# A two-layer graph network on one core: counts as weights, narrow key tables, last groups set aside, and 64 more edge tiles counted

## What was changed

- Layer 0 counts 848 tiles instead of 784 (106 groups instead of 98) and gathers the others.
- A dense product had a block of node features as its weights and 128 columns of counts moving, two for each tile of nodes; now the counts are the weights and 256 feature columns move, one for each tile of nodes. Its result has destinations on the partitions, so ScalarE copies it out of PSUM and TensorE transposes it before VectorE adds it. The blocks of layer 0 have two PSUM banks in turn instead of one.
- Key tables of the first 302 counted tiles hold 4, 5 or 6 destinations for each tile of source nodes instead of 10, in smaller bins.
- The first two gathered groups of layer 0 and the first one of layer 1 are gathered last, and added to the sums of the counted part. In the last group of each layer every tile has a semaphore of its own.
- Checks of the windows are dealt out over every second slot.

```diff
-    HG = GB
+    HG = GB + 8
     HT = HG * KT
-    REGIONS = ((0, 184, 8), (184, 250, 6), (250, 362, 4), (362, 392, 3), (392, 470, 3), (470, 666, 2), (666, 784, 1))
+    REGIONS = ((0, 56, 8), (56, 112, 4), (112, 250, 2), (250, 302, 2), (302, 362, 4), (362, 392, 3), (392, 470, 3),
+               (470, 666, 2), (666, 784, 1), (784, HT, 1))
+    WIDTHS = ((0, 176, 4), (176, 250, 5), (250, 302, 6), (302, HT, WB))
-    DENSE = C * NA
+    DENSE = NA
+    ASIDE, ASIDE1 = 2, 1
+    order0 = list(range(HG + ASIDE, NG)) + list(range(HG, HG + ASIDE))
+    order1 = list(range(HG1 + ASIDE1, NG)) + list(range(HG1, HG1 + ASIDE1))
...
-                                              (0.72, 0.93, 0.215, 0.22, 0.4, 0.7), 2)
+                                              (0.72, 0.93, lambda t: 0.005 + 0.0214 * width_of[t], 0.32,
+                                               lambda t: 0.2 + 0.02 * width_of[t],
+                                               lambda t: 0.15 + 0.055 * width_of[t]), 2)
...
-                    ).then_inc(s_rows[b], 16)
+                    ).then_inc(s_last[k] if seq in (NR - 1, NR + NR1 - 1) else s_rows[b], 16)
...
-            for g in range(NR):
-                gather(g, HG + g, h0_rows, src_idx[:, HG + g])
+            for n, g in enumerate(order0):
+                gather(n, g, h0_rows, src_idx[:, g])
...
+            def stage_super(i, of, stage):
+                act.wait_ge(s_dense, i + 1)
+                if i >= 1:
+                    act.wait_ge(s_dturn, i)
+                nc.scalar.copy(stage, of[:, 0:D]).then_inc(s_staged, 1)
...
-                nc.tensor.matmul(bank[COUNT[n % 2]][:, 0:KEYS], e_node[:, t // NN % 2, t % NN], e_key[:, t % NE],
+                cols = NA * width_of[t]
+                nc.tensor.matmul(bank[COUNT[n % 2]][:, 0:cols], e_node[:, t // NN % 2, t % NN], e_key[:, t % NE, 0:cols],
                                  start=t == a, stop=t == z - 1).then_inc(s_count, 1)
...
-                mm = nc.tensor.matmul(bank[DENSED][:, c * WD:(c + 1) * WD], h[:, a, c * P:(c + 1) * P],
-                                      cnt[:, i % 2, a], start=a == 0, stop=a == NA - 1)
+                mm = nc.tensor.matmul(bank[DENSED[i % 2]][:, 0:D], cnt[:, i % 2, a], h[:, a], start=a == 0, stop=a == NA - 1)
...
-                mm = nc.tensor.matmul(bank[DENSED1][:, c * R * W1N:(c + 1) * R * W1N], h1_at[a][:, c * P:(c + 1) * P],
-                                      cnt1[:, a].rearrange("p r w -> p (r w)"), start=a == 0, stop=a == NA - 1)
+                mm = nc.tensor.matmul(bank[DENSED1][:, 0:D], cnt1[:, a].rearrange("p r w -> p (r w)"), h1_at[a],
+                                      start=a == 0, stop=a == NA - 1)
...
+            def turn_super(i, of, stage):
+                pe.wait_ge(s_staged, i + 1)
+                for c in range(C):
+                    last = nc.tensor.transpose(of[:, D + c * P:D + (c + 1) * P], stage[:, c * P:(c + 1) * P], ident[:])
+                last.then_inc(s_dturn, 1)
```

More of the change, by code:

```diff
@@ L73, in lay @@
                 elif may_tile:
+                    pe -= pe_tile(t)
+                    dve -= dve_tile(t) + (dve_bin(t) if t + 1 in bin_ends else 0.0)
                     t += 1
-                    pe -= pe_tile
-                    dve -= dve_tile + (dve_bin if t in bin_ends else 0.0)
                     if t == last_tile[k]:
@@ L156, in gnn_program @@
     bin_start = [a for a, _ in bins]
+    width_of = [w for a, z, w in WIDTHS for _ in range(a, z)]
+    assert all(width_of[a] == width_of[z - 1] for a, z in bins) and WIDTHS[-1][2] == WB
     def node_at(tile):
         return expected_node(tile * P, N, E)
-    HOTW = max(int(node_at(bin_start[supers[-1][0]])) + DRIFT + WD + 2,
+    ASIDE, ASIDE1 = 2, 1
+    JOINT = int(node_at(HT)) // P
+    order0 = list(range(HG + ASIDE, NG)) + list(range(HG, HG + ASIDE))
+    HOTW = max(int(node_at((HG + ASIDE - 1) * KT)) + DRIFT + W, int(node_at(bin_start[supers[-1][0]])) + DRIFT + WD + 2,
                (int(node_at(HT) + DRIFT + WB) // P + 1) * P)
@@ L202, in hot_ready, with ring_ready @@
             if i + 1 == NSUP or after - DRIFT >= P * (j + 1):
-                return -(-(dense_at[i] + 1) // KT)
+                return -(-(dense_at[i] + 3) // KT)
+    def ring_ready(j):
+        for r in range(1, NR - ASIDE):
+            if node_at((HG + ASIDE + r) * KT) - DRIFT >= P * (j + 1):
+                return PRE + r
+        return PRE + NR - ASIDE
     def tail_ready(j):
[L206 to L209, removed]
+        return PRE + NR if j == JOINT else ring_ready(j)
     def is_hot(j):
-        return P * j < node_at(HT) + DRIFT + WB
+        return j <= JOINT
     def is_tail(j):
-        return P * (j + 1) > node_at(HT) - DRIFT
+        return j >= JOINT
     plan = {}
-    for ready, j in sorted((hot_ready(j) if is_hot(j) else tail_ready(j), j) for j in range(NT)):
-        r = ready
+    for ready, j in sorted((tail_ready(j) if is_tail(j) else hot_ready(j), j) for j in range(NT)):
+        r = max(ready, CHECKED)
         while r in plan:
@@ L252, in evacuated_by, with staged_by, turned_by @@
         return bin_of[t] if t < HT + HT1 else NBIN + NBIN1
+    def staged_by(s):
+        return dense_done(s - 1) // DENSE
+    def turned_by(s):
+        return staged_by(s - 1)
     def supers_by(s):
-        return dense_done(s - 1) // DENSE
+        return turned_by(s - 1)
+    assert all(dense1_by[min(dense1_at[i] + 4, len(dense1_by) - 1)] <= (i + 1) * DENSE for i in range(NSUP1))
+    assert all(dense_by[min(dense_at[i] + 4, NSLOT - 1)] <= (i + 2) * DENSE for i in range(NSUP))
     assert evacuated_by(clear_at[-1] + 2) < supers[0][1] and counted(LATE - 1) == HT
-    merges = {tail_ready(j): j for j in range(NT) if is_hot(j) and is_tail(j)}
+    merges = {ring_ready(JOINT): JOINT}
+    assert [j for j in range(NT) if is_hot(j) and is_tail(j)] == [JOINT]
     freed = [(r, j) for r in range(ROUNDS) for j in ((merges[r],) if r in merges else ()) + (
@@ L274, in gnn_program @@
     NTB = len(type_bins)
-    type_bins = [(a, z) for a, z in type_bins if a <= (NG - 1) * KT + WHOLE]
-    first_bin = [sum(1 for a, _ in type_bins if a < g * KT) for g in range(NG + 1)]
-    CALM = HG1 + HOT1 + 2
+    bin_at = {a: n for n, (a, _) in enumerate(type_bins)}
+    bins_of = [[b for b in type_bins if b[0] // KT == g and b[0] <= (NG - 1) * KT + WHOLE] for g in order1]
+    type_bins = [b for some in bins_of for b in some]
+    first_bin = [sum(len(some) for some in bins_of[:r]) for r in range(NR1 + 1)]
     bin_bank, bin_former = [], []
-    for n, (a, _) in enumerate(type_bins):
-        bin_bank.append(n % 2 if a < CALM * KT else n % 4)
+    for n in range(len(type_bins)):
+        bin_bank.append(n % 2 if n < first_bin[HOT1 + 2] else n % 4)
         bin_former.append(max((i for i in range(n) if bin_bank[i] == bin_bank[n]), default=None))
+    LAST_BIN = len(type_bins) - 1
+    LAST_BANKS = (bin_bank[LAST_BIN], (bin_bank[LAST_BIN] + 1) % 4)
+    assert first_bin[NR1 - 1] == LAST_BIN
     def bin_needs(n):
+        if n >= first_bin[NR1 - ASIDE1]:
+            return 0
         top = int(node_at(type_bins[n][0]) + DRIFT + WS - 1) // P
@@ L289, in final_ready @@
     def final_ready(j):
-        for r in range(1, NR1):
-            if node_at((HG1 + r) * KT) - DRIFT >= P * (j + 1):
+        for r in range(1, NR1 - ASIDE1):
+            if node_at((HG1 + ASIDE1 + r) * KT) - DRIFT >= P * (j + 1):
                 return r
-        return NR1
+        return NR1 - ASIDE1
     JOIN = final_ready(0)
     finals = {}
-    for r, j in sorted((max(final_ready(j), 0 if j else HOT1 + 2), j) for j in range(NT)):
+    for r, j in sorted((final_ready(j) if j else NR1, j) for j in range(NT)):
         while r in finals:
@@ L305, in gnn_program, with typed_part @@
     ROUNDS1 = max(finals) + 2
-    assert final_order[0] == 1 and sorted(final_order[k] for k in range(NT) if final_order[k]) == [
+    assert final_order[0] == 1 and final_order[-1] == 0 and finals[NR1] == 0 and sorted(final_order[k] for k in range(NT) if final_order[k]) == [
         j for j in final_order if j]
[L309 to L315, removed]
+    def typed_part(r, q):
+        g, every = order1[r], []
+        for n in range(first_bin[r], first_bin[r + 1]):
+            a, z = type_bins[n][0] - g * KT, min(type_bins[n][1] - g * KT, tiles_of(g))
+            some = [(n, c, k, k == a, k == z - 1) for c in range(C) for k in range(a, z)]
+            every += sorted(some, key=lambda mm: (mm[2], mm[1])) if r == NR1 - 1 else some
         return every[len(every) * q // KT:len(every) * (q + 1) // KT]
@@ L322, in bins_after @@
             return []
-        return [n for n, c, _, _, last_one in typed_part(HG1 + r, q) if c == C - 1 and last_one]
+        return [n for n, c, _, _, last_one in typed_part(r, q) if c == C - 1 and last_one]
     def tiles_of(g):
@@ L328, in group_of @@
     def group_of(seq):
-        return HG + seq if seq < NR else HG1 + seq - NR
```

(98 more changed lines are left out.)

220 lines of the change are left out of this document (123 added, 97 removed).

## The program it belongs to

```python
h = relu(layernorm(x))
agg = segment_sum(h[src], dst, num_segments=6250)          # layer 0
x = x + relu((h + eps * h + agg) @ W1 + b1) @ W2 + b2
h = relu(layernorm(x))
hx = einsum('ni,rio->rno', h, weight)                      # layer 1, 8 relations
agg = segment_sum(hx[edge_type, src], dst, num_segments=6250)
x = x + agg * 0.5**0.5 + h_bias + (h @ loop_weight) * 0.5**0.5
```

## Baseline

| | before |
|---|---|
| time, median of 3 runs | 2851.9 us (2850.84 to 2852.31) |
| profiled execution: time, span | 2848.66 us, 2846.9 us |
| mean granted TensorE clock, share of full speed | 0.938 |
| TensorE matmul busy (share of the span) | 2446.0 us (86%) |
| GpSimd busy | 2086.6 us (73%) |
| ScalarE busy | 1438.6 us (51%) |
| VectorE busy | 1337.1 us (47%) |
| indirect DMAs issued by GpSimd | 2142, mean 959 ns |

### Its profile

One profiled execution on the slowest core, in us unless ns is written; L12 is line 12 of the kernel. 1 busy time (PEld: TensorE's weight loads), 2 busy tenths in 40 slices (PEclk: granted clock), 3 DMA queues, 4 the chain that ended last, 5 costly groups with the idle time before them and its releaser, 6 DMA issues.

```text
span 2846.9 us, 51844 instructions
## 1 busy us (share of the span) xinstructions
PE 2446.0 (86%) x17266; PEld 2229.8 (78%) x17266; DVE 1337.1 (47%) x3361; ACT 1438.6 (51%) x3278; POOL 2086.6 (73%) x2160
## 2 busy tenths in 40 slices
PE   2789999999999995779888798899899878888888
PEld 1568889999999994568778687788789767777777
DVE  7876666666677633442332533433432133333332
ACT  6775665554544314555454554554554444444443
POOL 4577777777777776777777777777777777777774
PEclk8799999999999997899999899999999989998999
DMA  8334444444444445433333333333343444444442
GB/s 247 103 111 116 121 123 122 129 129 124 127 132 124 119 132 181 128 102 108 108 108 108 106 112 108 112 113 110 108 116 112 121 113 117 117 115 117 120 117 80
DMA packets 162461, 342.70 MB, mean 120 GB/s; under 512 B 39627, under 2 KB 92809, under 8 KB 162194
## 3 DMA queue, kind: packets, MB, share of 16 engines
q0 software_dynamic: 102912, 280.90, 35.0%
q1 hardware_dynamic: 58604, 56.08, 6.2%
q10 hardware_dynamic: 678, 2.40, 0.3%
HBM read 311.95 MB, written 27.27 MB: 119 GB/s over the span
## 4 chain that ended last, share of the span: by engine, by line
POOL 32%; PE 15%; issue 11%; DVE 2%; DMA 1%; DVEq 1%; ACT 1%; ACTq 0%
POOL rows L784 32%; PE psum L1797 5%; PE psum L1836 4%; PE psum L1709 3%; DMA rows<-h_rows,src_idx 1%; PE psum L1672 1%; DVE big L1498 1%; PE psum L1825 1%; DVEq L1489 1%; ACT big L979 0%; DVE big L1336 0%; ACT onehot L935 0%; PE psum L1755 0%; DMA rest_rows<-x 0%; PE psum L1748 0%
## 5 line engine op out<-in xcount | busy, mean ns | idle before, releaser
L784 POOL DMA_INDIRECT rows<-h_rows,src_idx x2142 | 2055.0, 959 | 699.9 <-issue 641.4
L1797 PE MATMUL psum<-onehot,rows 128*128 128x128 f32 x5452 | 842.1, 299 | 247.9 <-DMA rows<-h_rows,src_idx 207.5
L1797 PEld LDWEIGHTS psum<-onehot,rows 128*128 128x128 f32 x5452 | 764.9, 210 | 312.0 <-DMA rows<-h_rows,src_idx 231.1
L935 ACT ACTIVATE onehot<-iota_p,typed 128x128 f32<-128x128 f32 x1368 | 418.0, 388 | 418.3 <-PE psum L1797 417.6
L1498 DVE TENSOR_TENSOR big<-big,psum 128x256 f32 x789 | 331.8, 421 | 611.9 <-PE psum L1797 489.6
L1728 PE MATMUL psum<-onehot,rows 128*128 128x80 f32 x3116 | 452.8, 270 | 25.3 <-DMA rows<-h_rows,src_idx 25.2
L1728 PEld LDWEIGHTS psum<-onehot,rows 128*128 128x128 f32 x3116 | 432.5, 196 | 46.2 <-DMA rows<-h_rows,src_idx 31.2
L1694 PE MATMUL psum<-big 128*128 128x128 f32 x2744 | 413.5, 279 | 8.9 <-DVE big L1319 8.8
L1694 PEld LDWEIGHTS psum<-big 128*128 128x128 f32 x2744 | 395.2, 194 | 23.3 <-DVE big L1319 9.9
L890 ACT ACTIVATE e_node<-e_far,one 128x512 f16<-128x512 f16 x246 | 177.6, 722 | 340.1 <-PE psum L1679 210.6
L1836 PE MATMUL psum<-store,big 128*128 128x256 f32 x1568 | 346.4, 379 | 0.0
(11 more groups left out here) (174 smaller groups left out, 1677.8 us busy)
## 6 DMA issues: line engine op xcount, KB each, us to landing
rows<-h_rows,src_idx POOLq DMA_INDIRECT x2142
h_rows<-h SPq DMA_DIRECT2D x49, 128.0 KB
rest_rows<-x SPq DMA_DIRECT2D x49, 128.0 KB
w<-rest_rows SPq DMA_DIRECT2D x49, 128.0 KB, 3.0
rows<-in_x_dram SPq DMA_DIRECT2D x12, 512.0 KB, 9.7
h_rows<-big SPq DMA_DIRECT2D x12, 512.0 KB, 5.2
x_in<-in_x_dram SPq DMA_DIRECT2D x48, 128.0 KB
out_dram<-w SPq DMA_DIRECT2D x48, 128.0 KB
```

The costliest lines, as they stand in the source:

```text
L784: pool.indirect_dma_start(out=rows[:, b, k], out_offset=None, in_=table, in_offset=bass.IndirectOffsetOnAxis(ap=of[:, k:k + 1], axis=0),). ...
L935: last = nc.scalar.activation(onehot[:, seq % 2, k], iota_p[:], ACT.Square, bias=typed[:, g, k:k + 1], scale=-1.0)
L1797: mm = nc.tensor.matmul(bank[bin_bank[n]][:, c * P:(c + 1) * P], rows[:, b, k, c * P:(c + 1) * P], onehot[:, seq % 2, k], start=first_one, ...
```

## On the chip

New time over old: 1.0198, so slower.

| | before | after |
|---|---|---|
| time, median | 2852.11 us (2850.84 to 2853.24) | 2907.24 us (2904.13 to 2911.86) |
| ratio | | 1.0198, 95% interval 1.0186 to 1.0210 |
| profiled span | 2846.9 us | 2910.0 us |
| indirect DMAs | 2142 | 2078 |
| TensorE busy | 2446.0 us | 2478.7 us |

The account below looks back on a forecast made before the run. GpSimd's gather instructions, 1.25 us each, were taken to bound both gather stages, with TensorE close to the limit. Gains of 50 us from gathers, 17 at the end and 8 at the layer border sum to 75: 2777 us, range 2745 to 2812.

Parts of the forecast that it names:

- 64 gathers fewer are 80 us, if nothing else becomes the limit: First layer, GpSimd: counting 64 more edge tiles removes 64 gathers at 1.25 us each, 80 us.
- TensorE's work stays as it was, about 890 us, against 894 us of gathers, so 50 of the 80 us come: First layer: TensorE's added and saved work balance at about 890 us; gathers would end in 894, so 50 us count.
- Dense work +51 us: First layer, TensorE: dense blocks of 21.2 instead of 22.0 us, about 17 instead of 14, 360 instead of 309 us.
- Narrow tables save 40 us less 14 us, fewer scatter instructions 26 us: First layer, TensorE: narrow key tables save perhaps 40 us, 64 wide tiles add about 14, 256 fewer scatters return 26.
- The tails give 17 us at the end and 8 us at the border of the layers: Set-aside groups shorten the 42 us behind the last gather by 17 us, and the layer border by 8 us.
- The way to a slower time: First layer: TensorE, staging and 133 more VectorE evacuations stall each other, 1.40 us a slot, about 2885 us; slower had 0.05.

## Review

### Why the prediction was wrong

The forecast was 2777 us, 75 us faster; the kernel took 2907.24 us, 55 us slower (ratio 1.0198).

The main cause: the 64 added tiles gave TensorE some 50 us more work in layer 0, a stage in which it had little room left. Work is here what its instructions take from one start to the next, added up: 923.4 us before, 972.7 us after. Counting 64 more tiles fills three more blocks of 128 destinations, each 22.0 us of dense products (374.0 / 17), and adds 64 count products of 0.207 us; the 64 gathers taken away spare TensorE only 256 scatter instructions of 0.112 us. By these prices it is +66 +13 -29 = 50 us. The 17th block begins at tile 839 and holds nine tiles, but costs as much as a full one. With 784 tiles counted again and all else of the change kept the kernel took 2850.51 us, 1.0003 of the time before, so that the rest of the change by itself neither gained nor lost; with half of the columns of layer 0's dense products left out it took 2781.78 us. How much the added tiles cost hangs on how the work is dealt out: with a better price for a dense product in the static tables 2869.01 us (last point below).

Point by point:

- *64 gathers fewer are 80 us, if nothing else becomes the limit.* The price of a gather is right: 1.25 us before and after. But in the stage each gathered group carries its share of counting and dense products, and the stage ends when TensorE is through; GpSimd waited 171.9 us for it instead of 15.3.
- *TensorE's work stays as it was, about 890 us, against 894 us of gathers, so 50 of the 80 us come.* This is the step that failed, in two ways. The work did not stay. At the prediction's own prices the added tiles cost TensorE 52 us (three blocks of 21.2, plus 14, less 26), and the narrow tables (40) and the new form of the products (12) were to pay for them. With 784 tiles counted and all the rest of the change in place the work was 920.5 instead of 923.4 us: dense products -8.0, count products -30.1, but scatter products +28.6 and the rest +6.6, so that 3 us were saved instead of 52. And there was not room for 50 us. Before, work and 81 us of idle time filled 1004 of the 1008 us of gathers; 25.2 us of the idle time was a wait for gathered rows, so that unchanged work could have ended some 25 us sooner (estimate, with all other waits as they were). After, that wait was gone, but the idle time was 78.6 us all the same, because TensorE waited 50.8 instead of 20.5 us for VectorE's additions of bins. A busy share of 95.5% was read as "close to the limit", rightly, but then 50 us were taken out of what was left.
- *Dense work +51 us.* Nearly right: 317.5 to 374.0 us, 17 blocks. That 256 moving columns cost as much as twice 128 was right as well: with the old form put back the kernel took 2913.09 us, 6 us more, hardly clear of the spread. The Trainium skill, "TensorE: Matmul & The Clock Gate", section "Back-to-back issue gap", gives 518 cycles for 512 columns as the gap of an isolated matmul; at 2.4 GHz that is an estimate of 0.216 us. The trace has just this for 256 columns of fp32, so that an fp32 column took as long as two of these; 490 columns of fp16 took 0.207 us.
- *Narrow tables save 40 us less 14 us, fewer scatter instructions 26 us.* Mis-sized: count products fell from 179.9 to 162.7 us (-17 instead of -26; with 784 tiles counted the tables saved 30, and the wide tiles added 13), and scatter rose from 329.0 to 333.1 us in spite of 257 instructions fewer in the account. Behind 300 us scatter did fall as forecast for fewer instructions, by 20 us; up to 300 us it rose by 24 (by 32 with 784 tiles counted). Between 60 and 150 us, busy 73.5 of 90 us (63.1 before), TensorE ran at a granted clock of 0.52 of full speed, mostly at 1.2 GHz, where it had 0.76 before, and a scatter instruction took 0.207 us on average instead of 0.125 between 50 and 150 us. This did not decide the outcome: with 784 tiles the clock there was 0.58, and the time was that of before.
- *The tails give 17 us at the end and 8 us at the border of the layers.* The first was a misreading: the chain passes a gather's landing at 2803.31 us, but the last gather starts at 2817.06. Behind it 29.8 us passed, now 32.4, since three output tiles of 8 us each still stand there one after the other. The border of the layers gave 3.6 us.
- *The way to a slower time: TensorE, staging (the copy out of PSUM and the transposes) and 133 more evacuations on VectorE stall each other, 2885 us.* It had a chance of 0.05, and its number lies nearer than the forecast, but only a part of its mechanism shows: TensorE's waits for VectorE's additions of bins grew by 30 us. The new form with its staging is not to blame: with the old form of layer 0's products put back the kernel took 2913.09 us. Nor are the evacuations by themselves: with 784 tiles counted 69 of the 133 were still there, these waits were 18.6 us, and the time was that of before.
- *Not foreseen: the price in the static tables that deal the work out over slots.* They deal it out as if a dense product cost 0.32 us; it costs 2 x 0.216 = 0.43. With 0.43 in the tables of both layers and 848 tiles the kernel took 2869.01 us (1.0064); with 784 tiles and 0.43 the ratio was 0.9946. So the added tiles cost 1.95% at the wrong price and 1.18% at the better one, and the price costs 1.34% with 848 tiles and 0.57% with 784 (16 us, of which the profiled executions, on different chips, show 9). In layer 0 the better price gave back 25.6 us with 848 tiles and nothing with 784: there the two causes feed each other. The prediction had no term for layer 1, whose gathers took 18.1 us more although no tiles were added to it; the price gave back 14.5 of them (8.8 of 16.0 with 784 tiles), and the rest was not followed up.

That the price works by slots with more work in them than fits is inferred from the account (with 0.43, idle falls by 15.6 us and work by 10.0 us in layer 0); no run shows it slot by slot. Nor was the effect of the narrow key tables or of the set-aside groups tried alone.

### What to carry to other kernels

When work moves from one engine to another, add up all that the receiving engine does in that stage by spacing from start to start, with its idle time, and set it against the stage; if the sum is nearly the stage, moved work costs about its full price however small the other engine's waits look. The room that is left is the idle time in which the receiving engine waits for the work that is taken away (here 25 of 1004 us). Price it in whole units: a block that is opened for nine tiles costs as much as a full one. Where a static table deals out work, its prices have to be measured again whenever an instruction changes shape.

### What the runs showed of the hardware

- A matmul of fp32 appears as two instructions. One with 128 moving columns took 0.11 us to the next start, one with 256 columns 0.216 us; doubling the columns at half the number of instructions gains 3% (22.7 to 22.0 us a block).
- Fewer moving columns than 128 gained little in fp32, where each instruction has new weights: of the four instructions that scatter a tile, with 80 columns each, the first took 0.07 us to the next start and the others 0.112, as with 128 columns. In fp16 the time followed the columns: count products, each with new weights, took 0.084 us with 196 columns, 0.105 with 245 and 0.207 with 490 (at the full clock). The Trainium skill, "TensorE: Matmul & The Clock Gate", section "LDWEIGHTS (loading the stationary operand)", puts the load, in ns, at the number of weight columns divided by 1.2; for 128 that is an estimate of 107 ns. The 0.112 us in fp32 lie close to it; the 0.084 us in fp16 lie below it, so that for fp16 the measurement holds and not this rule.
- An indirect DMA instruction keeps GpSimd 0.95 us busy and came every 1.25 us (the median of every run), in both layers, as long as buffers were free.
